# Last feed-forward layer of a two-layer decoder: activations stationary, hidden values transposed afterwards

### What does this kernel compute?

```python
logits = x @ W_router
expert_idx = jnp.argmax(logits, axis=-1)
h = jnp.einsum('th,ehi->tei', x, W1) + b1          # H = 128, I = 512, E = 4
h = jax.nn.gelu(h, approximate=False)
onehot = jax.nn.one_hot(expert_idx, E, dtype=x.dtype)
intermediate = jnp.einsum('te,tei->ti', onehot, h)
y = intermediate @ Wo + bo + x
y = _layer_norm(y, ln_gamma, ln_beta)
```

### Which lines change?

The expert's hidden layer is now computed with `fT` stationary and 512 columns of weights moving, which gives rows by hidden values; the Gelu follows, then four transposes and a copy from PSUM (ScalarE) restore the layout that the output product takes. Both routers read their logits from PSUM without a copy to SBUF, and VectorE's steps there are fewer by one each. Fourteen products of zeros are run on TensorE at the start. The digit strings of all four engines in `ORDER` are replaced.

```diff
-             "xT2", "logits", "gexp", "shared_silu", ...
+             "xT2", "gexp", "shared_silu", ...
-             "xT5", "lqs", "probs3", "probs3", "oT3", "xT6", "flg", "fmT", "fact"],
+             "xT5", "lqs", "probs3", "probs3", "oT3", "xT6", "fmT", "fact", "fgT"],
...
 ORDER = {
     "pool":
-        "012301230123000010121010121232123333223301230123000111222333...
+        "012301230123001002103012112021321323233301230123000111222333...
...
+            pool.memset(zeros[:, :], 0.0).then_inc(warm, 1)
...
-                def router():
-                    act.wait_ge(ev["gate"][s], nth(n, "gate"))
-                    act.activation(lg[s][:, :], b[s][1][:, 128:128 + NE], ACT.Copy).then_inc(ev["logits"][s], 1)
...
-                    act.activation(pr[s][:, :], lg[s][:, :], ACT.Exp, bias=sm[s][:, 19:20],
+                    act.activation(pr[s][:, :], b[s][1][:, 128:128 + NE], ACT.Exp, bias=sm[s][:, 19:20],
...
-                def expert_logits():
-                    act.wait_ge(ev["flogits"][s], nth(n, "flogits"))
-                    act.activation(lg[s][:, 0:NF], b[s][1][:, 128:128 + NF], ACT.Copy).then_inc(ev["flg"][s], 1)
...
+                def hidden_out():
+                    act.wait_ge(ev["fgflip"][s], nth(n, "fgflip"))
+                    act.activation(fgT[s], b[s][0], ACT.Copy).then_inc(ev["fgT"][s], 1)
...
-                    dve.wait_ge(ev["logits"][s], nth(n, "logits"))
-                    link(dve.tensor_reduce(sm[s][:, 16:17], lg[s][:, :], AX.X, ALU.max))
-                    dve.tensor_scalar(sm[s][:, 19:20], sm[s][:, 16:17], -1.0, None, ALU.mult).then_inc(ev["top"][s], 1)
+                    dve.wait_ge(ev["gate"][s], nth(n, "gate"))
+                    dve.tensor_reduce(sm[s][:, 19:20], b[s][1][:, 128:128 + NE], AX.X, ALU.max, negate=True)\
+                        .then_inc(ev["top"][s], 1)
...
-                    dve.wait_ge(ev["flg"][s], nth(n, "flg"))
-                    link(dve.tensor_reduce(sm[s][:, 16:17], lg[s][:, 0:NF], AX.X, ALU.max))
-                    link(dve.tensor_scalar(sm[s][:, 19:23], lg[s][:, 0:NF], sm[s][:, 16:17], None, ALU.is_equal))
+                    dve.wait_ge(ev["flogits"][s], nth(n, "flogits"))
+                    logits = b[s][1][:, 128:128 + NF]
+                    link(dve.tensor_reduce(sm[s][:, 16:17], logits, AX.X, ALU.max))
+                    link(dve.tensor_scalar(sm[s][:, 19:23], logits, sm[s][:, 16:17], None, ALU.is_equal))
...
-                    link(dve.tensor_scalar(sm[s][:, 19:23], k32("iota")[:, 0:NF], sm[s][:, 16:17], None, ALU.is_equal))
                     by_part = mk[s][:, :].rearrange("p (a c) -> p a c", a=4)
-                    dve.tensor_copy(by_part[:, 0:3, 0:NF], sm[s][:, 19:23].unsqueeze(1).to_broadcast([128, 3, NF]))\
-                        .then_inc(ev["fchosen"][s], 1)
+                    dve.tensor_scalar(by_part[:, 0:3, 0:NF], k32("iota")[:, 0:NF].unsqueeze(1).to_broadcast([128, 3, NF]),
+                                      sm[s][:, 16:17], None, ALU.is_equal).then_inc(ev["fchosen"][s], 1)
...
             ident = k32("ident")
+            pe.wait_ge(warm, 1)
+            for _ in range(14):
+                pe.matmul(b[SLOTS - 1][1], zeros[:, 0:128], zeros[:, :], start=True, stop=True)
...
                     pe.wait_ge(ev["fT"][s], nth(n, "fT"))
+                    for e in range(NF):
+                        pe.matmul(b[s][0], fT[s][:, T * e:T * e + T], w(5, "w1")[:, FI * e:FI * e + FI],
+                                  start=(e == 0), stop=False)
+                    pe.matmul(b[s][0], mT[s][:, :], row("f1"), start=False, stop=True).then_inc(ev["fh"][s], 1)
+
+                def flip_hidden():
+                    pe.wait_ge(ev["fact"][s], nth(n, "fact"))
                     for c in range(4):
-                        to = b[s][0][:, 128 * c:128 * c + 128]
-                        for e in range(NF):
-                            pe.matmul(to, w(5, "w1")[:, FI * e + 128 * c:FI * e + 128 * c + 128],
-                                      fT[s][:, T * e:T * e + T], start=(e == 0), stop=False)
-                        last = pe.matmul(to, row("f1")[:, 128 * c:128 * c + 128], mT[s][:, :], start=False, stop=True)
-                    last.then_inc(ev["fh"][s], 1)
+                        last = pe.transpose(b[s][0][:, T * c:T * c + T], fg[s][:, 128 * c:128 * c + 128], ident)
+                    last.then_inc(ev["fgflip"][s], 1)
 
                 def expert_out():
-                    pe.wait_ge(ev["fact"][s], nth(n, "fact"))
-                    chunked_output(fg, 4, w(5, "o"), "fo", "fy")
+                    pe.wait_ge(ev["fgT"][s], nth(n, "fgT"))
+                    chunked_output(fgT, 4, w(5, "o"), "fo", "fy")
```

More of the change, by code:

```diff
@@ L67 @@
             "v1", "xT1", *attention(1, "q", "probs", "oraw", "probs", "oraw", "oT"), "mlp_act",
-            "xT2", "logits", "gexp", "shared_silu", "silu", "silu", "maskT", "square", "sumsT", "outsT", "time_part", "lks", "lvs",
+            "xT2", "gexp", "shared_silu", "silu", "silu", "maskT", "square", "sumsT", "outsT", "time_part", "lks", "lvs",
             "xT4", "gate_exp", *attention(2, "q", "v", "probs", "oraw", "probs", "oraw", "oT"),
-            "xT5", "lqs", "probs3", "probs3", "oT3", "xT6", "flg", "fmT", "fact"],
+            "xT5", "lqs", "probs3", "probs3", "oT3", "xT6", "fmT", "fact", "fgT"],
     "dve": ["var0", *attention(0, "kx", "shifted", "shifted", "onorm"), "x_taken",
@@ L80 @@
            "xflip5", "lq", *attention(3, *2 * ("scores", "flipped", "mixed"), "oflip", "y"),
-           "xflip6", "flogits", "fflip", "fspread", "fh", "fy"],
+           "xflip6", "flogits", "fflip", "fspread", "fh", "fgflip", "fy"],
 }
@@ L96 @@
     "pool":
-        "012301230123000010121010121232123333223301230123000111222333012301230001001021101231221233332233012301230001"
-        "112223330123012300000110121012321221333322330123012300011122233301230123000010120110123122132333223301230123"
-        "00112233",
+        "012301230123001002103012112021321323233301230123000111222333012301230010010210210132123213232333012301230001"
+        "112223330123012300100012013121022132123323330123012300011122233301230123001001020121013212321323233301230123"
@@ L100 @@
+        "01102323",
     "act":
[L101 to L104, removed]
@@ L105 @@
-        "302121302300210101012303120213012333002313222133112022300100233111210033121220301313212033220201321320312301"
-        "323010032101132022133023001320112203133122033011021323002011212302013132302013103021213023002101010132012302"
-        "12301233300132231233112022300103031121130203121220301313201233220201323120312330130120030211130222133323",
-    "dve":
[L109 to L115, removed]
@@ L116 @@
-    "pe":
[L117 to L126, removed]
@@ new lines @@
+        "010011223332010123200310123012300231121203203311223003102021312312303010201232011332001231310323200121130221"
+        "033020131102220103231313220013013212020313123023120313021301021302230131202003131102022113033220131032102302"
+        "310132213320130122300310212031321230310002312201133120023113023230012110322103302013012321010223131232001310"
+        "321202031312302312031302130012312023013120200133110202213310322013013210230230113221203130312230031021023132"
+        "123030102013212103330211203021332001112302201330201301122301220313132200131032120203132130233120103120310213"
@@ new lines @@
+        "202301312023001311020221313302021310320123021301312232301301232003102021313213203010201232011333012201223103"
+        "3001113202210330210231022101230313132200131032120203131320233120130120310231202301312323",
+    "dve":
+        "013201012323012031000123112203312323012031200311220013320022311010331002312213310232031020103001210121123213"
+        "220323033123123013021003211220333102012130213300112031022132332300011102201323312023130201030121122303312323"
+        "012031200311220330100232112100331012032132301232031001020031210121123212230323033132123013021003211220333102"
+        "012130213300110230122132332003011102220133312023130210300121122303312323012031200311220331020013221100310321"
+        "022133130232013001030201210121123212230323033123123013021003121220333102012130213300112031012232332000311102"
+        "202313312023130210030112122303312323012031200311220330120022311001331201220331312032013001032001210121123213"
+        "220323033123123013020013121220333102012130213300112031012233232300112233",
@@ new lines @@
+    "pe":
+        "001101322031230102132020310320101310231230103220213112032031233120213023010302102310213212313203031012122303"
+        "300101202101233130210302302103211213102320213332100321130220010231312132020103103102132012023201312303132032"
+        "031201213201301321301302013012031202132123032031321302020131301202012130312302102301301320121321023023031213"
+        "221033120330211230230103020123120132132132030310121323200301102011202130330132023021032111103223221303103202"
```

(18 more changed lines are left out.)

### What does the profiler show before the change?

How to read it: one execution, slowest core, us unless ns; L and a number is a source line. 1 busy time by engine, 2 the same in 40 slices (tenths; PEclk the granted TensorE clock), 3 DMA queues, 4 the chain that set the end, 5 groups by cost and what they waited for, 6 DMA issues and landing times.

```text
span 964.1 us, 21181 instructions
## 1 busy us (share of the span) xinstructions
PE 914.5 (95%) x8704; PEld 728.0 (76%) x8704; DVE 686.6 (71%) x1992; ACT 425.3 (44%) x872; POOL 285.6 (30%) x564
## 2 busy tenths in 40 slices
PE   5989999999999999999999999999999999999996
PEld 3657875799766897589966688569996679857996
DVE  5886878665588688866468778876647867786742
ACT  1437445433244745433234583543224466444331
POOL 4112253102611225321442124511152212631015
PEclk9999999999999999999999999999999999999998
DMA  6500000000000000000000000000000000000000
GB/s 198 210 7 2 1 6 5 2 1 1 10 9 6 2 1 7 3 2 2 4 10 12 1 2 4 6 2 2 1 6 7 1 1 2 1 2 2 1 1 12
DMA packets 7856, 13.38 MB, mean 14 GB/s; under 512 B 2288, under 2 KB 6512, under 8 KB 7280
## 3 DMA queue, kind: packets, MB, share of 16 engines
q1 hardware_dynamic: 7760, 12.04, 3.7%
HBM read 10.99 MB, written 1.05 MB: 12 GB/s over the span
## 4 chain that ended last, share of the span: by engine, by line
PE 80%; DVE 7%; ACT 7%; POOL 3%; issue 2%; DMA 1%; SPq 0%; POOLq 0%; DVEq 0%; ACTq 0%
PE banks L841 12%; PE banks L824 10%; PE banks L1016 6%; PE banks L964 5%; PE banks L850 5%; PE banks L1054 5%; PE banks L916 4%; PE banks L885 4%; PE banks L1006 3%; PE banks L994 3%; ACT big L385 3%; PE banks L980 2%; PE banks L987 2%; PE banks L831 2%; DVE top L580 2%; DVE big L581 2%
## 5 line engine op out<-in xcount | busy, mean ns | idle before, releaser
L580 DVE TENSOR_REDUCE top<-banks 128x8 f32<-128x960 f32 (+1 forms) x128 | 151.9, 1186 | 55.9 <-PE banks L1006 25.9
L314 POOL TENSOR_TENSOR rstd<-mean_var,powers 128x1 f32<-128x1 f32 x128 | 24.8, 194 | 519.4 <-DVE mean_var L555 519.4
L385 ACT ACTIVATE big<-banks 120x1024 f32<-120x1024 f32 (+1 forms) x128 | 129.7, 1025 | 107.2 <-PE banks L841 107.1
L581 DVE TENSOR_TENSOR big<-banks,top 128x960 f32<-128x960 f32 (+1 forms) x128 | 152.5, 1191 | 4.4
L841 PE MATMUL banks<-const,big 128*120 128x128 f32 (+1 forms) x1024 | 136.0, 278 | 2.6 <-DVE big L581 2.3
L841 PEld LDWEIGHTS banks<-const,big 128*120 128x120 f32 (+1 forms) x1024 | 113.6, 141 | 22.5 <-issue 11.6
L824 PE MATMUL banks<-extra,q_heads 32*128 32x512 f32 (+1 forms) x384 | 108.4, 641 | 3.7 <-ACT extra L390 2.0
L315 POOL TENSOR_TENSOR rstd<-rstd,powers 128x1 f32<-128x1 f32 x128 | 72.9, 570 | 10.0
L365 ACT ACTIVATE xT<-banks 128x128 f32<-128x128 f32 x80 | 22.2, 278 | 115.7 <-PE banks L785 114.8
L916 PEld LDWEIGHTS banks<-xT,weights 128*128 128x128 f32 x512 | 67.3, 192 | 2.1
L850 PE MATMUL banks<-big,v_ones 128*32 128x128 f32 (+1 forms) x1536 | 59.0, 278 | 10.2 <-ACT big L385 9.9
(11 more groups left out here) (193 smaller groups left out, 1701.5 us busy)
## 6 DMA issues: line engine op xcount, KB each, us to landing
weights<-weights_dram SPq DMA_DIRECT2D x1, 2048.0 KB, 16.4
weights<-weights_dram SPq DMA_DIRECT2D x1, 1801.0 KB, 11.2
weights<-weights_dram SPq DMA_DIRECT2D x1, 1410.0 KB, 19.4
x_in<-x_dram SPq DMA_DIRECT2D x16, 64.0 KB, 1.7
const<-c_dram SPq DMA_DIRECT2D x2, 512.0 KB, 9.4
out_dram<-xl SPq DMA_DIRECT2D x16, 64.0 KB, 1.5
const<-c_dram SPq DMA_DIRECT2D x1, 770.0 KB, 6.5
raw_rows<-rows_dram SPq DMA_DIRECT2D x3, 256.2 KB, 6.0
```

What stands on the lines that cost most here:

```text
L385: act.activation(probs[s][0:keys, :], banks[s][0:keys, :], ACT.Exp, scale=scale)\
L580: link(dve.tensor_reduce(largest, sc, AX.X, ALU.max))
L581: dve.tensor_tensor(shifted[s][:, 0:8 * keys].rearrange("p (i j t) -> p i j t", i=2, j=4), sc, largest.unsqueeze(3).to_broadcast([128, 2, ...
```

### What were the times without the change?

| | before |
|---|---|
| median of 3 runs (lowest to highest) | 966.99 us (966.94 to 969.68) |
| profiled execution, its span | 965.93 us, 964.1 us |
| TensorE products busy | 914.5 us, 95% |
| TensorE weight loads busy | 728.0 us, 76% |
| VectorE busy | 686.6 us, 71% |
| ScalarE busy | 425.3 us, 44% |
| GpSimd busy | 285.6 us, 30% |
| mean granted TensorE clock | 0.995 of full speed |

### What happened to the run time?

New time over old: 1.0137, so slower.

The changed kernel takes 983.47 us (median of 6 executions, 972.88 to 992.95) against 967.0 us before (6 executions, 965.27 to 969.68): a ratio of 1.0137, 95% interval 1.0103 to 1.0171. It is slower, by 16.5 us between the two medians. The ratio goes by the executions in the fast state, without the one of 992.95 us, and is not the quotient of the medians: by it the loss is 10 to 16.5 us. The profiled execution took 982.79 us, with a span of 981.0 us (964.1 before).

What follows compares the result with a forecast made beforehand. The prediction took TensorE, busy for 914.5 of the 964.1 us, to set the time where the change acts. Its terms, +2.5 + 1 - 3.5 - 3 = -3 us, gave 964 us, range 955 to 972.

Steps and rivals of the forecast that it cites:

- the new inner layer: Last feed-forward: products 3.7 us instead of 4.0, transposes 0.45 us; net about +0.15 us per sequence, +2.5 us over 16.
- the tail: End of the kernel: extra ScalarE copy and dropped router copies, on engines with room, cost perhaps +1 us.
- the start: First 23 us: dummy products bring the fast pace forward; about 5 us could go, inputs hold some back: -3.5 us.
- the new order: Between start and tail: new sequences reclaim part of some 32 us of TensorE's idle time, -3 us, the least certain term.
- the clock: At the start: some 13 us of TensorE work before 23 us runs at the slow pace, which dummy products could shorten.
- the extra copy: ScalarE, after the transposes: about 0.6 us, costing little where four sequences overlap; part of perhaps +1 us in the tail.
- strongest counter-case: TensorE slowed again by its first real product, new order fills no better: about 971 us; chance of slower 0.27.

### Why was the prediction wrong?

The prediction was 964 us, three less than before, as a sum of four terms: +2.5 us for the new inner layer, +1 for the tail, -3.5 for the start and -3 for the new order. The kernel took 983.47 us against 967.0.

**The main cause is the order of work.** The prediction counted on the new sequences to reclaim 3 us of some 32 us in which TensorE is idle between start and tail, and called that the least certain term. It has the wrong sign: from 24 us to the last 19 us this idle time grew from 31.5 to 40.7 us. With the new sequences alone, and the same instructions as before, the kernel took 992.74 us against 966.92 (ratio 1.0260, 1.0227 to 1.0293), with 49.7 us idle there. In the whole change TensorE waits 11.0 us for the probabilities, 4.8 for the shifted scores, 2.8 for the copied keys and 2.6 for the kept hidden values (9.9, 2.3, none and 0.6 before), and only 0.4 us for the Gelu and the new copy. The first four waits are there with the new sequences alone (11.4, 5.0, 2.8 and 2.6 us) and with the old inner layer put back under the rest of the change (11.3, 5.3, 2.8 and 2.6 us). In the two kernels with the new layer in sequences made from the old ones they come to 12.4 and 11.2 us in all, against 21.2 in the whole change and 12.8 before. And the old inner layer put back returned nothing: a span of 972.0 us at a clock of 0.997, against 971.0 us at 0.994 for the whole change, one execution each.

**The second step that failed is the clock, which the prediction used only for the start.** In the whole change the granted clock fell to 0.50 (1.2 of 2.4 GHz) five times ahead of the tail, against once before. By the granted clock in windows of 3 us TensorE fell behind by an estimated 15.4 us in these, against 1.7: 13.7 of the 16.9 us between the two profiled spans (981.0 - 964.1). That is at most what the clock cost. Executions of the same changed kernel give less: 971.0 us at a mean clock of 0.994, 982.3 at 0.980, 985.6 at 0.975, and so 10.0 us from the first to the profiled one (981.0 at 0.982). The other 6.9 us are there at nearly the clock of before: what the waits, the inner layer and the tail cost, less the 6.1 us won at the start.

The fall looked at closely came behind a stretch in which TensorE waited several times, for 1.11 us at most, and was busy for 1.80 of the last 3 us. Another came behind the wait of 2.6 us for the kept hidden values. The Trainium skill, page "TensorE: Matmul & The Clock Gate", section "A second HAM failure mode: psum-queue depth-cycling", tells of another kernel, of bf16 products that cycle through PSUM banks, in which "the PE micro-idles between MM groups frequently enough that HAM oscillates" (HAM is its name for what sets the clock, MM for a product). The trace agrees in that only short waits, 1.11 us the longest, stand ahead of the fall at 393 us; they are waits for other engines. That waits bring the falls was not tested by itself. They are not enough: with the inner layer alone TensorE was idle for 62.9 us and the clock stayed at 0.995.

**The cost of the new inner layer was sized rightly on TensorE, and its chain is cheap only in the right order.** The prediction had 3.7 us for the products and 0.45 us for four transposes, +0.15 us for each sequence. The trace has 3.49 + 0.22 = 3.71 us and 0.44 us. It put the extra copy on ScalarE "on engines with room", at perhaps 1 us in the tail. In the whole change that held, with 0.4 us of waits for the Gelu and the copy. It does not hold for every order: with the inner layer alone, in the old order fitted to it, the kernel took 985.41 us against 966.92 at a clock of 0.995. TensorE waited 7.2 us for the copy, and 4.4 us for masked inputs, although ScalarE was busy for only 44% of the time. The tail of the whole change grew by 3.6 us instead of 1, but about 3 us of that are GpSimd's: it normalizes four sequences at the end, one after the other, and not three.

**The start gain came in the whole change, but not from the dummy products alone.** The prediction gave 3.5 us to them. In the whole change the first transposes of scores began 6.1 us earlier (16.04 against 22.15 us). Two falls of the clock in the first 120 us, 5.1 us by the same estimate against 1.7 for the one before, took part of it back, and 3.4 us were left at the last router product of the fourth sequence, at 241.18 us. Added alone to the kernel before, the dummy products changed nothing: 966.23 against 966.31 us (ratio 1.0003, 0.9970 to 1.0037). There a wait of 2.20 us for the second input followed the first products, and the scores ran at the slow pace again. The prediction named nearly this as its strongest counter-case, an engine that has slowed again by the first real product and a new order that fills no better. It put that at 971 us, because it left the order at zero and the clock later on out.

**Neither part is harmless, and the parts don't add.** The new order alone cost 25.8 us and the new inner layer alone 18.5; together, with the dummy products and the router logits read from PSUM, which are neutral by themselves, 16.5. Why they don't add is not shown. Putting the old order back under the rest, with the transposes inserted, gave 987.5 us: it trades the waits of the new order for others, one of 2.42 us for the expert mask among them. So of the sequences tried none is good for the new layer, and that the order is the main cause does not mean that the old one would cure it. Reading the router logits from PSUM changed nothing (965.21 against 966.92 us, ratio 0.9997, 0.9978 to 1.0016).

What stays open: how much of the 16.5 us an order made for the new layer would return, and whether the clock falls by the waits themselves. An execution of the whole change at a clock of 0.994 took 972.88 us, so even nearly without falls it was not faster than before.

### What carries over to other kernels?

Where one engine is busy 95% of the time, the order of work can be as large a term as any operation (25.8 us here): a new sequence has to be priced by the waits that it makes, and not taken as a small gain. A step that is cheap on an engine with room still adds its latency to a chain, and the order has to hold work to cover it. Several short waits in a row may cost more than their sum, since TensorE's clock was at half behind them here, so the granted clock in small windows should be read before a loss is put down to the operations that were changed.

### What did the runs show of the hardware that was not expected?

- The clock fell behind waits of 1.11 us and less, and stayed at half for nearly 7 us although TensorE was busy throughout from 392 to 401 us. In the kernel with the new order alone it stayed low from 630 to 645 us, with TensorE busy for 2.20 and 2.68 us in the first two windows of 3 us and 3.00 in the next three.
- The same program gave mean clocks from 0.975 to 0.994 and spans from 985.6 to 971.0 us. The Trainium skill, page "TensorE: Matmul & The Clock Gate", section "What's actually happening", calls the start of the fast clock run-variable; here the falls in the middle of the kernel are so too.
- In the kernel before, the granted clock reads 1.00 between 8 and 22 us while scores take 2.08 us, which is their duration at 0.50 later on: the slow pace at the very start does not show in that column. With the dummy products alone it does: equal scores, 2.08 and 2.07 us, stand at 0.50 from 15 to 21 us. So the lower mean clock of that kernel (0.990 against 0.995, at the same time) is no loss of its own.
